# One program per filtered layer, even row transforms first, products brought back in 32 paced pieces

### Which function is being tuned?

```python
def _L0_conv_ref(x, h0, numerators, denumerator):      # _L3_conv_ref is the same
    a = jnp.pad(denumerator, ((0, 0), (0, 0), (1, 0), (1, 0)), constant_values=1.0)
    b = jnp.pad(numerators, ((0, 0), (0, 0), (0, 0), (1, 0), (1, 0)), constant_values=0.0)
    H_truncated = jnp.fft.rfft2(b, s=(l1, l2)) / jnp.fft.rfft2(a, s=(l1, l2))
    h_truncated = jnp.fft.irfft2(H_truncated, s=(l1, l2))
    H_full = h0 + jnp.fft.rfft2(h_truncated, s=(2 * l1, 2 * l2))[0]
    X = jnp.fft.rfft2(x, s=(2 * l1, 2 * l2), axes=(-3, -2))
    Y = jnp.einsum('...hwi,ijhw->...hwj', X, H_full)
    y = jnp.fft.irfft2(Y, s=(2 * l1, 2 * l2), axes=(-3, -2))
    return y[..., :l1, :l2, :]
...
x = x + _L0_conv_ref(_gn(x), ...)      # x: (4, 128, 128, 16) f32; _gn: group norm, 8 groups
x = x + _L1_conv_ref(_gn(x), ...)      # 8x8 patches: q, k, v, circular convolution, layer norm, output
x = x + _L2_conv_ref(_gn(x), ...)      # 3x3 convolution and bias
x = x + _L3_conv_ref(_gn(x), ...)
```

### What does the change do?

The three programs of a filtered layer become one, `filtered_layer`. Row transforms are put in a new order: all 16 even ones with five odd ones among them, then the other odd ones; the rows of group 0 are loaded six transforms after the last even one, in the midst of the stores. The rows ring takes the last slot of `c_shifted`, the normalized columns take `spare`, and PSUM tiles are shared by the stages. The products of groups 0 to 27 go to DRAM as before and are loaded in 32 pieces (64 or 48 partitions, two channels each) into the filter ring as its slots come free, paced by the progress of groups 29 to 31. The products of groups 28 to 31 don't go to DRAM: 32 moves of 32 KB, each from 16 partitions into one, bring them to their place. The way back goes by image, in six PSUM tiles, with the even halves of six units ahead of the odd products; each image of the output is stored after its four units.

```diff
-def spectrum(nc, image, source, layer, filt, scratch, const, tag):
+def filtered_layer(nc, layer, image, source, spare, filt, scratch, const, out_dram, tag):
+
+
+    N_BATCHES = GROUPS // RING
+    RUN = B * ROW - LAGS
+    FAR_AT, FAR = 2 * LAGS * NEAR, L - 2 * LAGS * NEAR
+    POINTS, HALVES_DONE = 11, 6
+    SPREAD = (0, 1, 2, 3, 5, 6, 7, 8)
+    LAST_BATCH = RING * (N_BATCHES - 1)
+    QUARTERS = 4
+    UNITS = [(quarter, b) for b in range(B) for quarter in range(QUARTERS)]
+    AHEAD = 6
+
+    ROW_ORDER = []
+    for i in range(C):
+        ROW_ORDER.append((0, i))
+        if i % 3 == 2:
+            ROW_ORDER.append((1, i // 3))
+    ROW_ORDER += [(1, i) for i in range(C // 3, C)]
+    LAST_EVEN = max(v for v, (par, i) in enumerate(ROW_ORDER) if par == 0)
+    FIRST_LOAD_AT = LAST_EVEN + 6
+    TURN_AT = {19: (slice(EVEN, SUM), 0), 22: (slice(EVEN, SUM), 1), 25: (slice(SUM, 3), 0), 28: (slice(SUM, 3), 1)}
 
     with ExitStack() as ctx:
         sb, ps, sem = allocators(nc, ctx, tag)
...
+        shifted = sb("shifted", [128, RING, 4, B, 2, HALF + LAGS])
+        odd = sb("odd", [128, 2, B, 1 + HALF])
+        both = sb("both", [128, 2, B, HALF])
+        rows = shifted[:, RING - 1]
+        cols = spare[:].rearrange("p a r n -> p (a r n)").rearrange("p (i b h) -> p i b h", i=C, b=B)
+        total = spare[:, 0].rearrange("p r n -> p (r n)").rearrange("p (k m t) -> p k m t", k=RING, t=HALF)
+        out = spare[:, 1].rearrange("p r n -> p (r n)")[:, 0:RING * B * L].rearrange("p (k b t q) -> p k b t q", k=RING, b=B, q=2)
+        prod = filt[:].rearrange("p k h j c n -> p (k h j c n)")[:, 0:2 * C * B * L].rearrange("p (o j n) -> p o j n", o=2, j=C)
+        acc = [[ps(f"acc{k}{phase}", [128, 2 * B, HALF]) for phase in range(3)] for k in range(2)]
+        direct = [ps(f"direct{k}", [128, B, FAR + 2]) for k in range(2)]
+        turn = [a[:].rearrange("p (b g) t -> p b (g t)", b=B) for a in (*acc[0], acc[1][2])]
+        freq = [acc[1][k][:].rearrange("p (b g) t -> p b (g t)", b=B) for k in range(2)]
+        tot = direct[1][:].rearrange("p b f -> p (b f)")[:, 0:64]
+        img = [a[:].rearrange("p (j g) t -> p j (g t)", j=4) for a in (*acc[0], *acc[1])]
...
+        def load_rows(eng, g, k, s):
+            at = scratch["spectrum"].rearrange("c i s n -> (c i) (s n)")[:, 4 * B * ROW * g + B * ROW * s:4 * B * ROW * g + B * ROW * (s + 1)]
+            eng.dma_start(shifted[:, k, s].rearrange("p b q t -> p (b q t)")[:, 0:RUN],
+                          bass.AP(tensor=at.tensor, offset=at.offset + 1, ap=[[L * B * ROW, 2 * C], [1, LAGS], [1, RUN]])).then_inc(rows_in[k], 16)
+
+        def move_products(eng, g, s, c):
+            f = FW * c + 4 * (g - GROUPS // 2) + s
+            eng.dma_start(prod[f:f + 1, 1], out[32 * s + c:32 * s + 32:2, g % RING].rearrange("p b t q -> p (b t q)")).then_inc(last_in, 16)
+
+        def piece(eng, g, k, m):
+            if m < 4:
+                load_filters(eng, filt, scratch, layer, g, k, m).then_inc(filt_in[k], 16)
+            else:
+                load_rows(eng, g, k, m - 4)
...
-            for u in range(2 * C):
-                i, par = u // 2, u % 2
-                sp.wait_ge(rows_ready, u + 1)
-                for part in range(2):
-                    sp.dma_start(scratch["spectrum"][part, i, par * FW:(par + 1) * FW],
-                                 rows[part * FW:(part + 1) * FW, u % 4].rearrange("p b q t -> p (b q t)")).then_inc(stored[u % 4], 16)
+            sp.dma_start(inv_w[:], const["inv_w"]).then_inc(inv_in, 16)
+
+            for v, (par, i) in enumerate(ROW_ORDER):
+                sp.wait_ge(rows_ready, v + 1)
+                for c in range(2):
+                    sp.dma_start(scratch["spectrum"][c, i, par * FW:(par + 1) * FW],
+                                 rows[FW * c:FW * (c + 1), v % 4].rearrange("p b q t -> p (b q t)")).then_inc(rows_stored[v % 4], 16)
+                if v == FIRST_LOAD_AT:
+                    for k in range(4):
+                        sp.wait_ge(rows_stored[k], 32 * len(range(k, LAST_EVEN + 1, 4)))
+                    for s in range(4):
+                        load_rows(sp, 0, 0, s)
+            for s in range(4):
+                load_rows(sp, 1, 1, s)
             for k in range(4):
-                sp.wait_ge(stored[k], 16 * 2 * (2 * C // 4))
+                sp.wait_ge(rows_stored[k], 32 * (2 * C // 4))
+
+            for m in range(8):
+                if m:
+                    sp.wait_ge(progress, SPREAD[m])
+                piece(sp, 2, 2, m)
+                piece(sp, 3, 3, m)
+            for n in range(1, N_BATCHES):
+                for k in range(RING):
+                    for m in range(8):
+                        sp.wait_ge(progress, POINTS * (RING * (n - 1) + k + 1) + SPREAD[m])
+                        piece(sp, RING * n + k, k, m)
+
+            def load_products(m):
+                par, pair, c = m // C, m % C // 2, m % 2
+                n = FW if par == 0 else 4 * (LAST_BATCH - GROUPS // 2)
+                sp.dma_start(prod[FW * c:FW * c + n, par, 2 * pair:2 * pair + 2],
+                             scratch["products"][FW * par:FW * par + n, 2 * pair:2 * pair + 2, c]).then_inc(odd_in if par else even_in, 16)
+
+            for k in range(RING):
+                sp.wait_ge(prod_stored[k], 16 * (N_BATCHES - 1))
+            for place, pieces in enumerate((range(0, 12), range(12, 24), range(24, 32))):
+                for m in pieces:
+                    sp.wait_ge(progress, POINTS * (LAST_BATCH + 1 + place) + max(0, m - pieces[0] - 1))
+                    load_products(m)
+                    if place == 2:
+                        if m == pieces[0]:
+                            sp.wait_ge(acc_out, LAST_BATCH + 3)
+                        move_products(sp, LAST_BATCH + 1, (m - pieces[0]) // 2, m % 2)
+            sp.wait_ge(acc_out, GROUPS)
+            for freq_at in range(2):
+                for c in range(2):
+                    move_products(sp, GROUPS - 1, freq_at, c)
+
...
+            for v, (par, i) in enumerate(ROW_ORDER):
+                if par == 0:
+                    pe.wait_ge(cols_ready, i + 1)
+                if v >= 2:
+                    pe.wait_ge(rows_ready, v - 1)
+                nc.tensor.matmul(freq[v % 2], fwd_w[:, par], cols[:, i], start=True, stop=True).then_inc(freq_ready, 1)
+                if par == 0 and i + 4 < C:
+                    turn_channel(i + 4)
+
...
+            def group(n, k):
+                g = RING * n + k
+                pe.wait_ge(rows_in[k], 64 * (n + 1))
+                if g == 0:
+                    pe.wait_ge(first_turned, 4)
+                    pe.wait_ge(cleared, 4)
+                else:
+                    pe.wait_ge(turned, 2 * g - 1)
+                if g == 1:
+                    pe.wait_ge(rows_ready, 2 * C)
+                if g >= 2:
+                    pe.wait_ge(acc_out, g - 1)
+                product(k, EVEN)
+                product(k, ODD)
+                far_product(k)
+                if g:
+                    pe.wait_ge(turned, 2 * g)
+                pe.wait_ge(rows_summed, g + 1)
+                product(k, SUM)
+
+            for n in range(N_BATCHES):
+                for k in range(RING):
+                    group(n, k)
+
+            def back(u, par):
+                quarter, b = UNITS[u]
+                for j in range(4):
+                    mm = nc.tensor.matmul(img[u % 6][:, j], prod[:, par, 4 * quarter + j, L * b:L * b + L], inv_w[:, par],
+                                          start=par == 0 and j == 0, stop=par == 1 and j == 3)
+                if par == 1:
+                    mm.then_inc(done, 1)
+
+            pe.wait_ge(inv_in, 16)
+            pe.wait_ge(even_in, 16 * C)
+            pe.wait_ge(acc_out, GROUPS - 1)
+            for u in range(3):
+                back(u, 0)
+            pe.wait_ge(acc_out, GROUPS)
+            for u in range(3, AHEAD):
+                back(u, 0)
+            pe.wait_ge(odd_in, 16 * C)
+            pe.wait_ge(last_in, 16 * 8 * RING)
+            for u in range(AHEAD):
+                back(u, 1)
+            for u in range(AHEAD, len(UNITS)):
+                pe.wait_ge(added, u - AHEAD + 1)
+                back(u, 0)
+                back(u, 1)
+
+        @block.gpsimd
+        def _(pool):
+            def sum_of_filters(n, k):
+                pool.wait_ge(filt_in[k], 64 * (n + 1))
+                sum_filters(nc.gpsimd, filt, k).then_inc(filt_summed, 1)
+
+            for k in range(EARLY):
+                sum_of_filters(0, k)
+            pool.wait_ge(freq_ready, 2 * C)
+            for n in range(N_BATCHES):
+                for k in range(RING):
+                    if RING * n + k >= EARLY:
+                        sum_of_filters(n, k)
+                    pool.wait_ge(rows_in[k], 64 * (n + 1))
+                    at = shifted[:, k].rearrange("p s b q t -> p (s b) q t")
```

(112 more changed lines are left out.)

210 lines of the change are left out of this document (68 added, 142 removed).

### What did one profiled run look like?

How to read it: one execution, slowest core, us unless ns; L and a number is a source line. 1 busy time by engine, 2 the same in 40 slices (tenths; PEclk the granted TensorE clock), 3 DMA queues, 4 the chain that set the end, 5 groups by cost and what they waited for, 6 DMA issues and landing times. The chain is left out here.

```text
span 3535.8 us, 82659 instructions
## 1 busy us (share of the span) xinstructions
PE 3239.9 (92%) x37272; PEld 2671.5 (76%) x37272; DVE 1570.7 (44%) x1926; ACT 1681.8 (48%) x1763; POOL 1257.6 (36%) x1018
## 2 busy tenths in 40 slices
PE   7999999589998699999899999999989978799996
PEld 6999998289997576666687776666678754499996
DVE  6788876411111434444765543343764454311111
ACT  3666665356553344444554434444454431455650
POOL 6888885055552102222540001222280000255550
PEclk9999999799999899999999999999999988899998
DMA  0333333877775521222133332121222353867765
GB/s 18 115 120 121 121 115 132 223 210 198 195 191 126 147 95 61 82 72 82 61 108 100 109 113 76 67 95 48 86 81 60 95 157 55 200 193 193 196 184 154
DMA packets 259193, 429.38 MB, mean 121 GB/s; under 512 B 27479, under 2 KB 105817, under 8 KB 257369
## 3 DMA queue, kind: packets, MB, share of 16 engines
q1 hardware_dynamic: 244746, 398.80, 38.8%
q10 hardware_dynamic: 14096, 25.31, 2.2%
HBM read 306.59 MB, written 114.29 MB: 119 GB/s over the span
## 5 line engine op out<-in xcount | busy, mean ns | idle before, releaser
L138 PE MATMUL m_bank<-xn,w 128*128 128x512 f32 x1536 | 618.3, 403 | 31.9 <-DVE m_store L1563 11.7
L139 PE MATMUL m_bank<-xn,w 128*128 128x512 f32 x1536 | 602.5, 392 | 0.0
L140 PE MATMUL m_bank<-xn,w 128*128 128x512 f32 x1536 | 601.9, 392 | 0.0
L802 PE MATMUL c_acc<-c_shifted,filt 128*32 128x224 f32 (+8 forms) x11264 | 455.4, 316 | 30.9 <-DMA c_shifted<-spectrum_dram 27.7
L802 PEld LDWEIGHTS c_acc<-c_shifted,filt 128*32 128x32 f32 x11264 | 441.8, 159 | 38.7 <-DMA c_shifted<-spectrum_dram 29.3
L581 ACT ACTIVATE filt<-filt 64x2048 f32<-64x2048 f32 (+3 forms) x256 | 424.7, 1758 | 20.4 <-PEq L18 11.0
L568 POOL TENSOR_TENSOR filt<-filt 64x1408 f32<-64x1408 f32 x64 | 259.5, 4055 | 486.8 <-DMA filt<-filters_dram 486.8
L129 ACT ACTIVATE w<-raw_weights 128x2048 fp32r<-128x2048 f32 x96 | 372.9, 3884 | 102.8 <-PE m_bank L140 101.5
L138 PEld LDWEIGHTS m_bank<-xn,w 128*128 128x128 f32 x1536 | 290.9, 189 | 173.1 <-issue 76.4
L133 DVE TENSOR_TENSOR w<-raw_weights,w 128x2048 fp32r<-128x2048 f32 x86 | 333.3, 3875 | 159.2 <-ACT w L129 159.2
L140 PEld LDWEIGHTS m_bank<-xn,w 128*128 128x128 f32 x1536 | 290.8, 189 | 62.9
(11 more groups left out here) (179 smaller groups left out, 6766.6 us busy)
## 6 DMA issues: line engine op xcount, KB each, us to landing
c_shifted<-spectrum_dram SPq DMA_DIRECT2D x256, 270.0 KB, 3.9
filters_dram<-f_stage SPq DMA_DIRECT2D x128, 512.0 KB, 3.5
filt<-filters_dram SPq DMA_DIRECT2D x240, 256.0 KB, 4.6
raw_weights<-in_L_conv_Wq SPq DMA_DIRECT2D x16, 2048.0 KB, 8.6
raw_weights<-in_L_conv_Wk SPq DMA_DIRECT2D x16, 2048.0 KB, 8.5
raw_weights<-in_L_conv_Wv SPq DMA_DIRECT2D x16, 2048.0 KB, 8.6
m_qf<-in_L_conv_Wout SPq DMA_DIRECT2D x128, 256.0 KB, 3.8
spectrum_dram<-s_rows SPq DMA_DIRECT2D x128, 136.0 KB, 2.4
```

Source lines behind the costliest of these rows:

```text
L138: pe.matmul(out, w[0], x[0], start=first, stop=False)
L139: pe.matmul(out, w[0], x[1], start=False, stop=False)
L140: return pe.matmul(out, w[1], x[0], start=False, stop=last)
L802: mm = nc.tensor.matmul(acc[k % 2][phase][32 * s:32 * s + 32, 0:B, LAGS * kb:HALF], filt[:, k, phase, :, :, 4 * kb + s].rearrange("p j c - ...
```

### How fast was the old version?

| | |
|---|---|
| time, median of 3 runs | 3535.72 us (3530.85 to 3551.88) |
| span of the profiled execution | 3535.8 us |
| TensorE busy | 3239.9 us (92%) |
| mean granted TensorE clock | 0.968 |
| VectorE, ScalarE, GpSimd busy | 1570.7, 1681.8, 1257.6 us |
| first and last product matmul, layer 0 | start at 714.4 us, last starts at 1122.5 us |
| first and last product matmul, layer 3 | start at 3067.8 us, last starts at 3476.1 us |
| DMA, mean | 121 GB/s |

### Did it help?

Faster: a run takes 1.1% less time than it did.

The changed kernel takes 3494.28 us (median of 4 runs, 3489.72 to 3505.90); the kernel before, run beside it, 3542.24 us (3530.85 to 3551.88). The ratio is 0.9886, 95% interval 0.985 to 0.9922: about 40 us off, 48 us by the medians. The direction was right; the time lies above the range of 3447 to 3492 us. Run again on another chip the ratio was 0.9912 (0.9884 to 0.9940).

A forecast was written before the change was run, and what follows sets the result against it. The prediction took the gain to lie at two seams of each of two filtered layers: 2 x (12 + 21) + 1 = 67 us off 3535.7, so 3469 us, with a range of 3447 to 3492 us.

The forecast's parts named there:

- 12 from starting the products before all rows are stored: Seam between row transforms and products: group 0 starts some 11 us earlier, clock returns 1 us; about 12 us per layer.
- 21 from fetching products before the last group ends: Seam from last product to end of way back: 32 us instead of 52.6, so 21 us per layer.
- Transforming even rows first costs nothing: Row transforms: SyncE's 64 stores, 42.96 us, set the pace, so the new order costs nothing.
- The rows of group 0 land before the last transforms, 11 us: Start of products: group 0's loads among the stores delay the last transforms about 2.5 us; group 0 starts some 11 us earlier.
- A shorter pause gives 1 us of clock back: Stretch after the first seam's gap, at granted clock 0.85: a shorter pause brings part back, counted as 1 us.
- 7.3 MB just fit under the last three groups: Product loads during the last three groups: about 7.3 MB at 219 GB/s take 33 us and fit into 38 us.
- The last moves take 8 us, of which 5.4 are hidden: Behind the last product: group 31's 32 KB moves take 8 us; six even half units hide 5.4 us.
- 8 and 23.3: Way back: 8 us of moves, then 23.3 us for 16 units of 1.79 us less the hidden 5.4 us.
- The rival, moves served one after another at 3.5 us each, 3660 us: 32 single-partition moves per layer take 112 us, about 95 us late; time near 3660 us; slower by over 1%: chance 0.03.
- Output by image, 1 us: Very end of the kernel: storing the output by image saves perhaps 1 us.

The follow-up runs named there:

- second trace: The changed kernel once more, word for word, on another chip: 3510.06 us, ratio to the kernel before 0.9912.

### Why was the prediction wrong?

The forecast was 67 us off: 33 us per layer, 12 from starting the products before all rows are stored and 21 from fetching products before the last group ends, and 1 us from the output. The ratio of 0.9886 says 40 us. The main cause of the shortfall is that the forecast put the transfers that now run beside the products at nothing. They weren't free: with the DMA engines full, TensorE stood waiting for its next instructions, every 256 instructions or a multiple of them, and after the longest of these pauses its clock fell again. The early start lengthened the first four groups of each layer by 2.5 and 7.9 us (3.3 and 4.1 us in a second trace), and the loads and moves of products the last four by 5.2 and 4.5 us (4.8 and 3.2 us). That is 20 us in the two layers, 15 us by the second trace. Of the 20 us 13 are pauses of TensorE, and some 5 the lower clock, an estimate from the time it was low; the rest no run explains. With 2 MB of filter loads moved out of the first groups into the transforms, the pauses there fell from 8.9 to 1.0 us in layer 3 and the first four groups from 61.5 and 64.7 to 54.5 and 55.4 us; leaving out the product loads brought the last four back from 53 to 49 us.

- **Transforming even rows first costs nothing: right.** The stretch from first normalized column to first product fell by 8.5 us; in the new order with group 0's rows loaded behind all stores it was the old 57 us.
- **The rows of group 0 land before the last transforms, 11 us: the size was off.** They landed 5.0 us after them, and the stretch gained 8.5 us. Asking for them three transforms sooner made it 2 us longer, since the stores of the rows then wait behind the loads and the last transforms behind the stores.
- **A shorter pause gives 1 us of clock back: wrong.** Group 0 still began at a granted clock of 0.50, the low level of 1.2 GHz, after a pause of 5 us, as it did at 0.51 after one of 13.7 us (means of its first 5 us). And the first four groups didn't gain 1 us, they lost 2.5 and 7.9. The forecast had the window that speaks against a gain: the DMA engines were full (a share of 1.03) in the first 16 us of products already.
- **7.3 MB just fit under the last three groups: right for the loads alone, and not for free.** With the moves left out the last load landed 2.5 us or more before the group's end, and the first image add came 5.7 us after it, as with neither loads nor moves. With the moves in the same queues the last load landed 5 to 10 us after the group, hidden only because the moves landed later still. In layer 3 the last four groups went from 0.24 to 0.92 of DMA share and grew by 4.5 us.
- **The last moves take 8 us, of which 5.4 are hidden: mis-sized.** In layer 3 they took 3.6 us of issue and 7.7 us of landing; in the two traces the last one landed 9 to 14 us after the group. Without moves the way back takes 28.7 us; with them it took 12 and 9 us more (7 and 10 in the second trace), where 32 us had been forecast (its terms, 8 and 23.3, give 31.3) and 40.5 and 37.3 came (35.7 and 38.5). A good part is where the moves write: with the products of one group spread over partitions four apart the last one landed 6.5 and 8.8 us after the group, near the 8 us forecast, and the way back took 31 and 33 us.
- **The rival, moves served one after another at 3.5 us each, 3660 us: it did not come.** Where a move writes matters though: moves of 128 KB into four neighbouring partitions took 16.8 us to land, and 7.5 us into partitions four apart.
- **Output by image, 1 us: right in kind,** 1.8 us.

Added up over the first pair of traces: 17 us from the earlier start, 10 us back in the first groups, 28.5 us from the way back, 10 us back in the last groups, 1.8 us at the end: 27 us, where 67 had been forecast. Of the 40 us between them 22 lie in the lengthened groups (20 lost, 2 counted as gain), 13.5 in the way back, which is the moves, and 5 in the start that came less early. The rest of that pair's 31.7 us lies in stretches that the change doesn't touch. The second trace gives 37 us for the same stretches, and of the 30 us that it lacks 17 lie in the groups and 10 in the way back. The measured ratio says 40 us. All of this stands against one trace of the kernel before, so the size of the groups' loss is known to some 5 us per layer and no better.

### What carries over to other kernels?

Removing a seam moves its transfers under running work. Before counting its pause as gain, work out the DMA share that the stretch will have with them, and charge for it where that comes near 1: the last four groups here had a share of 0.24, and their own share said nothing of what 0.92 would cost. The stretch that suffers is the one in which TensorE goes through many small instructions: products with 128x32 weights use 256 of them in some 5 us, the row transforms 154 in 28 us. So transfers whose destination stands empty earlier (here the filters of two groups) belong under the transforms, although the DMA engines are not idle there either (a share of 0.7 to 0.9). Moves on the critical path should go to partitions that are four apart rather than side by side. And a new order of consumption (by image instead of by quarter) must be judged with the transfers as they will be: here the way back was 12 to 14 us longer until the products came early.

### What did the runs show of the hardware?

- **TensorE can be starved of its instructions by data transfers.** The profile's page has a queue of its own for instructions, with 293 packets and 4.80 MB, 16 KB each; TensorE's 74,544 matmuls and weight loads make 293 packets of about 254 instructions. In the first and the last four groups of both layers the fifteen traces have 182 pauses of over 0.3 us that end with no semaphore. All of those that follow another in the same four groups come some 256 instructions, or a multiple of that, after it, and every one of the 182 ends 1.2 to 2.1 us after an instruction packet has ended. What differs is when the packet starts. In layer 3 it was 5.3 and 5.8 us after the end of the pause before it in the changed kernel, 3.4 and 2.9 us in the kernel before, 1.2 us with the filters loaded early; the pauses were 3.10 and 3.89 us, 1.09 and 1.07 us, and under 0.5 us. An engine that uses up a block in 4.5 to 5 us has no room for the longer delays. The Trainium skill, Runtime: NRT & Kernel Launch, Instruction fetch mechanics, says that the sequencer fetches blocks of 16 KiB, 256 instructions, through its own DMA queue and calls the cost mostly hidden. The trace agrees on the size of the blocks; with the DMA engines full it doesn't agree that the cost is hidden, and the measurement decides. Why the packet starts late, whether it waits behind data packets in the same DMA engines or is asked for late, no run shows.
- **A pause of the instructions costs clock too.** In each changed kernel that kept the early rows and the late filters of groups 2 and 3, the granted clock fell to 1.2 GHz once more within the first four groups, for 3.4 us or more, after pauses of 3.1 to 5.3 us. It did not in the kernel before, with the filters early, or with the rows late, where no pause was longer than 2.1 us. The length of one pause doesn't settle it: in the last four groups the clock fell after pauses of 1.93, 2.41 and 2.45 us in three cases and did not after one of 2.36 us.
- **Where a move writes sets how long it takes.** 128 KB from 64 partitions landed 16.8 us after issue in four neighbouring partitions and 7.5 us in four that are four apart; with 32 KB moves it was 7.7 and 5.3 us. The Trainium skill, SBUF - State Buffer, Door 1: The DMA port swizzle, has groups of four neighbouring partitions (60 to 63, for one) share one of 16 ports, and by its rule partitions four apart lie on different ones. The runs agree with that in kind. They did not try other distances, so they don't show that the port is the mechanism. How full the queues are counts as well: without product loads the last 32 KB move landed in 3.5 us on neighbouring partitions.
- **A queue's issues aren't constant.** Of the moves behind the last group of layer 3, the first took 0.52 us to issue and the second, on the same queue, 2.15 us.
